# Five banks of layer 1 a group on ScalarE instead of four

**Profile.** One profiled execution on the slowest core, in us unless ns is written; L12 is line 12 of the kernel. 1 busy time (PEld: TensorE's weight loads), 2 busy tenths in 40 slices (PEclk: granted clock), 3 DMA queues, 4 the chain that ended last, 5 costly groups with the idle time before them and its releaser, 6 DMA issues.

```text
span 200.0 us, 2939 instructions; the slowest of 8 cores (195.9 to 200.0 us)
## 1 busy us (share of the span) xinstructions
PE 184.8 (92%) x842; PEld 141.4 (71%) x842; DVE 147.3 (74%) x458; ACT 102.0 (51%) x325; POOL 133.7 (67%) x144
## 2 busy tenths in 40 slices
PE   6765299999998999999999999999999999999995
PEld 2564157776645777777867777787888888887994
DVE  6959102569986988987998998799989989985001
ACT  5811513966224546365854545595475656783011
POOL 4707799938827486857878786778879788883000
PEclk9979756999999999999999999999999999999999
DMA  5699600278887840004994000000000000000000
GB/s 119 138 281 325 210 7 0 64 159 193 184 178 181 177 108 2 0 3 103 257 410 205 2 3 0 0 0 0 0 5 0 0 0 2 0 5 2 0 0 3
DMA packets 4735, 16.63 MB, mean 83 GB/s; under 512 B 1488, under 2 KB 2050, under 8 KB 4239
## 3 DMA queue, kind: packets, MB, share of 16 engines
q1 hardware_dynamic: 3806, 16.23, 30.5%
q0 software_dynamic: 480, 0.12, 0.5%
q10 hardware_dynamic: 432, 0.07, 0.3%
HBM read 16.00 MB, written 0.43 MB: 82 GB/s over the span
## 4 chain that ended last, share of the span: by engine, by line
PE 80%; DMA 8%; DVE 4%; ACT 3%; issue 2%; POOL 1%; SPq 0%
PE y_ps L875 17%; PE y_ps L871 17%; PE y_ps L872 17%; PE x_ps L844 11%; DMA w_sb<-in_tables_a 5%; PE y_ps L926 4%; PE g_ps L886 4%; DMA l_right<-in_tbl,ids_sb 3%; DVE acc L719 3%; PE y_ps L753 2%; ACT x_place L512 2%; PE y_ps L806 2%; PE y_ps L780 2%; POOL l_right L425 1%; DVE products L678 1%
## 5 line engine op out<-in xcount | busy, mean ns | idle before, releaser
L543 ACT ACTIVATE scaled<-y_ps,x_t 128x128 f32<-128x128 f32 x256 | 73.2, 371 | 58.9 <-PE y_ps L875 58.2
L719 DVE SCALAR_TENSOR_TENSOR acc<-y_ps,x_t,acc 128x128 f32<-128x128 f32 x336 | 93.2, 340 | 10.3 <-PE y_ps L875 10.0
L457 POOL TENSOR_TENSOR scaled<-scaled 128x512 f32<-128x512 f32 x48 | 62.0, 1291 | 32.4 <-ACT scaled L543 31.1
L871 PE MATMUL y_ps<-w_hi,x_hi 128*128 128x512 f32 (+1 forms) x160 | 74.1, 463 | 0.4 <-ACT x_hi L533 0.4
L875 PE MATMUL y_ps<-w_hi,x_lo 128*128 128x512 f32 (+1 forms) x160 | 61.8, 386 | 0.5 <-DVE x_lo L684 0.5
L872 PE MATMUL y_ps<-w_lo,x_hi 128*128 128x512 f32 (+1 forms) x160 | 61.8, 386 | 0.0
L871 PEld LDWEIGHTS y_ps<-w_hi,x_hi 128*128 128x128 f32 x160 | 30.1, 188 | 11.0 <-issue 2.7
L872 PEld LDWEIGHTS y_ps<-w_lo,x_hi 128*128 128x128 f32 x160 | 30.1, 188 | 10.1 <-issue 4.8
L875 PEld LDWEIGHTS y_ps<-w_hi,x_lo 128*128 128x128 f32 x160 | 30.0, 188 | 6.9 <-DVE x_lo L684 1.0
L844 PE MATMUL x_ps<-products,w_sb 117*128 117x512 f32 (+1 forms) x56 | 26.1, 546 | 0.8 <-DVE products L678 0.7
L678 DVE TENSOR_TENSOR products<-l_left,l_right 117x512 f32<-117x512 f32 (+1 forms) x28 | 23.9, 852 | 0.4 <-DMA l_right<-x_rows 0.4
(11 more groups left out here) (126 smaller groups left out, 163.0 us busy)
## 6 DMA issues: line engine op xcount, KB each, us to landing
l_right<-x_rows SPq DMA_DIRECT2D x6, 546.0 KB
w_sb<-in_w SPq DMA_DIRECT2D x1, 2496.0 KB, 14.2
g_sb<-in_w SPq DMA_DIRECT2D x2, 512.0 KB
l_right<-x_rows SPq DMA_DIRECT2D x3, 312.0 KB
l_right<-x_rows SPq DMA_DIRECT2D x3, 273.0 KB
g_sb<-in_w SPq DMA_DIRECT2D x1, 768.0 KB
x_place<-in_wt SPq DMA_DIRECT2D x1, 768.0 KB, 8.8
g_sb<-in_w SPq DMA_DIRECT2D x1, 704.0 KB
```

The source lines that it names most:

```text
L457: nc.gpsimd.tensor_tensor(total, total, scaled[:, k, n, :], ALU.add).then_inc(pool_step, 1)
L543: end = nc.scalar.activation(scaled[:, g % 2, i, m * H:(m + 1) * H], y_ps[:, (NBANK * g + n) % YRING, m * H:(m + 1) * H], ACT.Copy, scale= ...
L719: nc.vector.scalar_tensor_tensor(into, y, x, into, ALU.mult, ALU.add).then_inc(stepped, 1)
L871: mm(out, hi, w1_hi[:, cols], start=True, stop=False)
```

**Old kernel.**

| What | Number |
|---|---|
| TensorE matmul busy, of the span | 184.8 us, 92% |
| VectorE busy | 147.3 us, 74% |
| ScalarE busy | 102.0 us, 51% |
| GpSimd busy | 133.7 us, 67% |
| busy from 170 to 180 us: TensorE, VectorE, ScalarE, GpSimd | 10.00, 9.08, 8.02, 8.85 us |
| waits of TensorE from 62 to 181 us | 0.5 us for x1_lo (L684), 0.4 us for products (L678) |
| waits of its weight loads, whole span | 1.7 us for L719, 1.1 us for products from 38 to 62 us |
| GpSimd's diagonal (L449) of groups 12, 13, 14 starts at | 153.87, 162.06, 169.73 us |
| x2 of group 15 (L736) | 182.51 us, 0.29 us long |
| TensorE's last filler before the contraction of group 15 (L914, two) | 182.42 us, 0.48 us |

**Reference program.**

```python
def _cin_layer(X0, Xi, W, b):
    H = W.shape[0]                       # 128
    F0_, Fi = (X0.shape[1], Xi.shape[1]) # 39, and 39 or 128
    Wr = W.reshape(H, F0_, Fi)
    return jnp.einsum('hjk,bjd,bkd->bhd', Wr, X0, Xi) + b[None, :, None]
...
for W, b in Ws:                          # layers 0, 1, 2
    Xi = _cin_layer(X0, Xi, W, b)
    res.append(Xi.sum(axis=2))
z = jnp.concatenate(res, axis=1)
h = jnp.concatenate([z, dense_ctx], axis=1)
h = jnp.maximum(h @ W_top1 + b_top1, 0.0)
h = jnp.maximum(h @ W_top2 + b_top2, 0.0)
y = h @ W_top3
```

**Patch.** From group 2 to 14 ScalarE takes banks 0, 2, 4, 6 and 8 in place of 0, 3, 5 and 8, so 20 fields and not 16; VectorE keeps banks 1, 3, 5, 7 and 9, 19 fields and not 23. Groups 0 and 1 stay as they are, and so does group 15, where ScalarE has banks 0, 2, 4 and 6. `scaled` grows from four to five slots for each of its two buffers. GpSimd's loop over ScalarE's banks has four adds a group in place of three. What the plan names by bank comes at the next own bank of the engine: ScalarE's x1_hi, due at bank 3, after bank 4; VectorE's products, x1_lo and sums at an even bank, after the odd one behind it.

```diff
-MAX_AB = 4
+MAX_AB = 5
...
     if g == NT - 1:
         return (0, 2, 4, 6)
-    return (0, 3, 5, 8)
+    if g < CHUNKS[1][0]:
+        return (0, 3, 5, 8)
+    return (0, 2, 4, 6, 8)
```

**Estimate beforehand.** The prediction took TensorE to bound the kernel through layer 1. It added 1.5 us for GpSimd's late group 15 to 200.8 us and took off 0.3 us for a recovered wait: 202.0 us, range 200.5 to 203.1.

**Outcome.** Run time went up by 3.4%.

The changed kernel takes 208.16 us (median of 4 runs, 206.88 to 208.65) where the kernel before takes 200.8 us. The ratio is 1.0344, with a 95% interval of 1.0302 to 1.0386. The forecast was 202.0 us, in a range that ended at 203.1.

What follows compares the result with a forecast made beforehand.

Steps and rivals of the forecast that it cites:

- TensorE bounds layer 1, and VectorE's relief is worth nothing there: Layer 1: TensorE is busy throughout, so moving four fields from VectorE to ScalarE moves nothing on its path.
- 0.3 us won back from a wait of TensorE for layer 0 products: TensorE's one wait of 0.4 us for layer 0 products: at best recovered, entered as 0.3 us off the time.
- the rival: TensorE's weight loads: lighter VectorE gives back 2.5 us, tail loses only 1, giving 199.3 us; no chance of its own.
- The delay comes out at the last contraction, with no slack behind it: Kernel's tail: group 15's contraction starts right behind x2, so it and all behind it move by about 1.5 us.
- Groups 13 and 14 make GpSimd late by 1.5 us: GpSimd, last two five-bank groups: the extra 1.38 us add makes group 13 0.57 us late, group 14 another 0.96.
- All groups before them absorb the add: GpSimd, groups 2 to 12: groups over 8.2 us absorb the add; group 12, of 8.19 us, comes out even.
- A wait costs its own length: Kernel's tail: the delay of about 1.5 us adds about 1.5 us to the time, with no term for the clock.

**Why the prediction was wrong.**

The kernel went from 200.8 to 208.16 us because of one thing, an extra 128x512 add on GpSimd in each of 13 groups. That add alone, put into the kernel before with the other engines left as they were, gave 207.81 us (ratio 1.0322 against 1.0344). GpSimd sums ScalarE's banks and so makes x2, the result of a group, which TensorE then multiplies with a diagonal (the contraction); for the last group, 15, everything behind waits for it. On the profiled core the loss of 6.8 us is 3.46 us by which this last contraction starts later, because GpSimd delivers late, and 3.28 us because TensorE's clock falls to half in the stretch in which it waits for GpSimd. With idle matmuls in these waits the clock stayed up and the kernel took 204.17 us.

- **TensorE bounds layer 1, and VectorE's relief is worth nothing there: right.** The last matmul of layer 1 starts at 179.61 us, and started at 179.73. With the new split kept in groups 2 to 8 and four banks from group 9 on, the kernel took 200.18 us, a ratio of 0.9974 whose interval (0.9936 to 1.0013) includes no change.
- **0.3 us won back from a wait of TensorE for layer 0 products: wrong, and small.** TensorE still waits 0.3 us for them from 62 to 181 us, 0.4 before.
- **A lighter VectorE, which reads its banks sooner, might give weight loads back up to 2.5 us (the rival): it gave nothing.** Over the whole span they waited 2.2 us for VectorE's sums and 2.4 us for its products, 1.7 and 1.1 before.
- **The delay comes out at the last contraction, with no slack behind it: right.** Its input x2 ends at 186.27 us and the contraction starts at 186.37; before, 182.80 and 182.91.
- **Groups 13 and 14 make GpSimd late by 1.5 us: right in kind, a little low.** With five banks in these two alone, x2 came 1.77 us late. An add was priced well: 1.40 us in a row of four (5.59 us), 1.38 estimated. The work of the two groups was 8.41 and 8.40 us, estimated at 8.24 and 8.31, and against their lengths before, 7.67 and 7.35 us, that makes 1.79 us.
- **All groups before them absorb the add, so group 15 starts "about 1.5 us late": wrong, the first step that failed.** The prediction took 8.2 us as the work of a group, judged group 12 at 8.19 to be even, and looked no further back. But GpSimd's work of a group with four adds was 8.40 to 8.69 us in groups 9 to 14, and before the change the same groups had lasted 8.16, 7.96, 8.50, 8.19, 7.67 and 7.35 us, less than that in all but group 11. That is 47.83 us for six groups (129.25 to 177.08 us), 7.97 each; after the change it needs 51.09 us for the same six (129.51 to 180.60), 8.52 each. Groups 2 to 8 were absorbed, with 0.26 us left over: groups 6 to 8 had lasted 27.18 us and took 27.08. Group 13 therefore began 1.73 us late, and 3.5 us in place of 1.5 arrived at the end. The numbers for this stood in the trace of the kernel before: the diagonals, which open a group on GpSimd, come there at 129.25, 137.41 and 145.37 us, 8.16 and 7.96 apart.
- **A wait costs its own length: wrong, the second step that failed, and as large.** The sum had no term for the clock, which was 1.00 to the end before. After, it fell at 183 us, behind a wait of 0.75 us for x2 of group 14 that the prediction did not have, and was at 0.50 in the windows from 184 to 192 us; the contraction took 1.40 us in place of 0.78, and the stretch from it to the end of layer 2 took 13.43 us in place of 10.15. With the same late x2 but the waits filled by idle matmuls, the clock stayed at 1.00 and the kernel took 204.17 us. With x2 only 1.77 us late and the wait not filled it took 204.96 us, by its ratio 3.7 us over the kernel before: even had the backlog been right, the forecast of 202.0 us would have been some 2 us short. Why the clock falls is not settled: on the profiled core it fell ahead of the longer wait of 2.13 us, which began at 184.24 us, and the idle matmuls also put dense work between narrow matmuls.

The Trainium skill, in "TensorE: Matmul & The Clock Gate", section "What's actually happening", says that "the default state is throttled, and activity releases the throttle", and gives the two levels as 1.2 and 2.4 GHz. By that rule the trace agrees: 0.50 and 1.00 are the levels of the windows that lie wholly in one, and the busy stretch of layer 2 brings the clock back. One measurement goes beyond it: with four banks from group 9 on, one core of eight lost the clock while TensorE was busy in every window.

GpSimd's instructions were also not of one length. From 111.43 us its diagonal took 1.17 us where 0.73 is usual, while a product of VectorE (two SBUF inputs, from 111.18 us, 0.84 us long) was running. Four adds took 6.20 us from 103.12 us, where two products lie in their time, and 5.59 us later. The Trainium skill, in "SBUF — State Buffer", section "Who interferes with whom", says that a VectorE instruction with two SBUF inputs contends with a GpSimd instruction that reads SBUF; the trace agrees with it, but no run took the products away. For the backlog this is at most a small part: the two examples lie in groups 6 and 7, which were absorbed, and in groups 9 to 14 the lengthened instructions come to some 0.6 us by an estimate (four adds from 155.78 us 5.86 us in place of 5.59, an x2 0.70 in place of 0.46, two folds 0.80 and 0.81 in place of 0.74), while the kernel before had such ones there too (a diagonal of 1.01 us at 145.37, a sum of 1.10 us at 152.27).

**What to carry to other kernels.**

Before moving work to a chain that ends on an engine off the critical path, write down that engine's work for one round and the length of every round, and carry the sum of the differences through all of them, never below zero: a backlog is carried, and the engine's average share (67% here) hides it. Then ask where the backlog comes out; here it was the last reduction, which has nothing behind which to hide. And price a new wait of TensorE with what follows it: if dense matmul work stands behind, the clock may fall and the wait cost about double, which idle matmuls in the waits prevented here.

**What the runs showed of the hardware.**

- In the profiled executions of the three kernels with late x2 and unfilled waits, the granted clock fell to 0.50 ahead of layer 2 or in it on 24 of 24 cores; in those of the kernel before and of the one with four banks from group 9 on, on 1 of 16; with the waits filled, on none of 8. From the contraction of group 15 to the end of layer 2, 10.15 us before, TensorE took 11.8 to 13.1 us with one wait of 1.8 us, and 13.2 to 13.9 us with two waits of 2.8 to 4.0 us together. So the clock's price was 1.6 to 3.8 us, about as much again as the waits.
- The fall need not come behind the long wait. In the full change it came ahead of it on three cores: at 182.0 us on core 0 (wait from 182.45), 180.5 on core 2 (from 181.30), and 183.1 on core 7 (from 184.24), each behind a wait of 0.46 to 0.80 us and narrow matmuls.
- It can fall with no wait at all. In the kernel with four banks from group 9 on, core 3 had x2 on time, no idle time noted ahead of the contraction at 180.78 us, and still a granted clock of 0.58 and 0.57 in the two windows from 182 us, where the seven other cores kept it; its layer 2 took 10.3 us. What made the difference between the cores stays open. The windows of core 3 (TensorE alone, granted clock):

```profile
180.00:182.00 2.00, 2.00 (x11) 1.00 0.00 0
182.00:184.00 2.00, 2.00 (x11) 0.58 0.00 0
184.00:186.00 2.00, 2.00 (x12) 0.57 0.00 0
186.00:188.00 2.00, 2.00 (x20) 1.00 0.00 0
```
